# Second layer's first slots: projection banks, order of the FFN pieces and own tiles in two steps

## The diff under test

- Group 1's six projections go to banks 7, 3, 4, 5, 7 and 6 instead of bank 7 alone; each waits for the reader of the one before in its own bank, and the first transposes, the products with v and the first output transpose wait until the projections in their banks are read.
- The third FFN piece moves from slot 0 to slot 1 and each later one by one place; there are three pieces in the tail instead of two, and the last two run on VectorE. Up to slot 1 TensorE does the projections before the piece's sums; in slot 1 VectorE does a query's low part before the first combination.
- The FFN waits for pieces quarter by quarter, not for all twelve.
- The own tiles are selected in two steps, the first already beside layer 0's FFN, and their low part is computed before the first piece's threshold.

```diff
-FIRST_BANKS1 = (3, 0, 7, 4, 5, 1)
+FIRST_BANKS1 = (3, 0, 7, 4, 5, 1, 7, 3, 4, 5, 7, 6)
-PIECES_AT1 = (-5, -3, 0, 1, 3, 5, 7, 9, 11, 13, 15, 16)
-VECTOR_PIECES1 = (PIECES - 1,)
+PIECES_AT1 = (-5, -3, 1, 3, 5, 7, 9, 11, 13, 15, 16, 17)
+VECTOR_PIECES1 = (PIECES - 2, PIECES - 1)
 def part_bank1(s):
-    return FIRST_BANKS1[s] if s < 6 else 7
+    return FIRST_BANKS1[s] if s < len(FIRST_BANKS1) else 7
+def part_before1(s):
+    return max([t for t in range(s) if part_bank1(t) == part_bank1(s)], default=None)
+def parts_in1(bank):
+    return max([s + 1 for s in range(len(FIRST_BANKS1)) if FIRST_BANKS1[s] == bank])
 def sums_bank1(f):
-    return 6 if PIECES_AT1[f] <= 0 else 2
+    return 6 if PIECES_AT1[f] <= 1 else 2
...
@@ up_gate / down
+            if f.rms:
+                pe.wait_ge(a1.ffw, 3 * t + 2)
...
+            if f.rms:
+                pe.wait_ge(a1.ffw, 3 * t + 3)
@@ project1
-                if s >= 6:
-                    pe.wait_ge(a1.projread, s if s > 6 else FIRST_BANKS1.index(7) + 1)
+                if part_before1(s) is not None:
+                    pe.wait_ge(a1.projread, part_before1(s) + 1)
+                elif part_bank1(s) == 6:
+                    pe.wait_ge(a1.fstep, 2 * max(f for f in range(PIECES) if sums_bank1(f) == 6) + 1)
@@ transposes1
-                if n == 0:
-                    pe.wait_ge(a1.projread, 6)
+                if n < 2:
+                    pe.wait_ge(a1.projread, parts_in1(3 + n))
@@ pv1
-                pe.wait_ge(a1.projread, 6 * g + 6)
+                pe.wait_ge(a1.projread, max(6 * g + 6, parts_in1(5)))
@@ otrans1
+                else:
+                    pe.wait_ge(a1.projread, parts_in1(6))
@@ TensorE, the slots
-                if piece_at1(n) is not None:
+                if n > 1 and piece_at1(n) is not None:
                     ffn_sums1(piece_at1(n), n)
                 for s in parts_at1(n):
                     project1(s, 1 if s in FIRST_HALF1 else None)
+                if n <= 1 and piece_at1(n) is not None:
+                    ffn_sums1(piece_at1(n), n)
...
-            ffn_sums1(PIECES - 2, UNITS1 - 1)
+            ffn_sums1(PIECES - 3, UNITS1 - 1)
...
-            ffn_sums1(PIECES - 1, UNITS1 - 1)
+            ffn_sums1(PIECES - 2, UNITS1 - 1)
...
             oproj1(PAIRS1 - 3)
+            ffn_sums1(PIECES - 1, UNITS1 - 1)
...
-            pe.wait_ge(a1.ffw, PIECES)
             ffn_pe(pe, mm, f1)
@@ VectorE
+            def own_selected(hf):
+                first = hf == 0
+                dve.wait_ge(f0.norm[POST], 2 * hf + 2)
+                if hf:
+                    dve.wait_ge(s_own, 2)
+                for i in range(2):
+                    tile = (0, 3)[i] if first else (1, 2)[i]
+                    by = sel[:, tile % 2:tile % 2 + 1]
+                    if first:
+                        last = nc.vector.tensor_scalar(ytmp[:, i], y[:, tile], by, None, ALU.mult)
+                    else:
+                        last = nc.vector.scalar_tensor_tensor(yo[:, i], y[:, tile], by, ytmp[:, i], ALU.mult, ALU.add)
+                    last.then_inc(s_own, 1)
...
                     xt_low(dve, 0)
+                    own_selected(0)
...
-            own_selected()
+            own_selected(1)
             xt_low(dve, 1)
-            ffn_weights1(0)
             dve.wait_ge(s_ownh, 1)
             nc.vector.tensor_tensor(xoTl[:], half_bank(OWN_BANK), r(xoTh[:]), ALU.subtract).then_inc(s_ownl, 1)
+            ffn_weights1(0)
...
-                if 0 <= n - 2 < UNITS1:
+                if 1 <= n - 2 < UNITS1:
                     combined1(n - 2)
...
+                if n == 1:
+                    for s in parts_at1(n):
+                        part_low1(s)
+                    combined1(0)
                 if piece_at1(n) is not None:
                     ffn_weights1(piece_at1(n))
...
-                if n > 0:
+                if n > 1:
                     for s in parts_at1(n):
                         part_low1(s)
...
+            ffn_weights1(PIECES - 2)
+            y_added1(PAIRS1 - 3)
+            ffn_kept1(dve, nc.vector, PIECES - 2)
             ffn_weights1(PIECES - 1)
-            y_added1(PAIRS1 - 3)
+            y_added1(PAIRS1 - 2)
             ffn_kept1(dve, nc.vector, PIECES - 1)
-            y_added1(PAIRS1 - 2)
             y_added1(PAIRS1 - 1)
```

More of the change, by code:

```diff
@@ L1185, in own_transposed @@
             def own_transposed():
-                pe.wait_ge(s_own, 2)
+                pe.wait_ge(s_own, 4)
                 for c in range(NC):
@@ L1229, in scores1 @@
                     pe.wait_ge(a1.exp, n - 1)
-                if slot == 0 and n:
-                    pe.wait_ge(a1.fstep, 2 * sum(at < n for at in PIECES_AT1) - 1)
+                beside = [f for f in range(PIECES) if PIECES_AT1[f] < n and sums_bank1(f) == 2]
+                if slot == 0 and beside:
+                    pe.wait_ge(a1.fstep, 2 * beside[-1] + 1)
                 if n == 1:
@@ L1295, in ffn_sums1 @@
                     pe.wait_ge(f0.add, 2)
-                elif n:
+                elif sums_bank1(f) == 2:
                     pe.wait_ge(a1.exp, min(n, UNITS1))
@@ L1639, in _ @@
             o_squares1(PAIRS1 - 3)
-            ffn_magnitudes1(PIECES - 1)
+            ffn_magnitudes1(PIECES - 2)
             probs_copy1(UNITS1 - 3)
@@ L1644, in _ @@
             probs_copy1(UNITS1 - 2)
+            ffn_magnitudes1(PIECES - 1)
             probs_copy1(UNITS1 - 1)
@@ L1933, in _ @@
             normalize_second(dve, f0, POST, 1)
[L1936 to L1941, removed]
             def maxima1(n):
@@ L2038, in _ @@
             combined1(UNITS1 - 3)
-            ffn_weights1(PIECES - 2)
+            ffn_weights1(PIECES - 3)
             maxima1(UNITS1 - 1)
```

## What the kernel has to compute

```python
x = _layernorm(x + _L0_attn_ref(x, ...)); x = _layernorm(x + _L0_ffn_ref(x, ...))
x = _layernorm(x + _L1_attn_ref(x, ...)); x = _layernorm(x + _L1_ffn_ref(x, ...))

def _L1_attn_ref(...):                      # H=16, KV=8, D=128, causal
    qkv = hidden_states @ Wqkv_w.T + Wqkv_b
    ...
    p = p1 - lam * p2                       # two softmax maps per head
    o = jnp.einsum('bhqk,bkhe->bqhe', p, v)
    o = o * rms * subln_w * (1.0 - LAMBDA_INIT)
    return o.reshape(B, S, H * D) @ out_w.T + out_b

def ternary_quant(w_fp32, g=64):            # layer 1's FFN weights
    w_g = w_fp32.astype(jnp.bfloat16).reshape(-1, g)
    scale = jnp.clip(jnp.mean(jnp.abs(w_g), axis=-1, keepdims=True), 1e-08, None)
    return (jnp.clip(jnp.round(w_g / scale), -1, 1) * scale)...
```

## The kernel as it stood

| what | value |
|---|---|
| median of three runs | 331.44 us |
| the profiled execution's own time | 331.88 us |
| its span on the slowest core (core 7) | 330.1 us |
| spans of the eight cores | 325.1 to 330.1 us |
| TensorE busy | 300.0 us (91%) |
| VectorE / ScalarE / GpSimd busy | 218.1 / 199.6 / 190.2 us |
| chain of work that ended last, by engine | PE 62%, DVE 14%, issue 8%, ACT 6%, POOL 6% |
| mean granted clock, core 7 (slowest) and core 3 (fastest) | 0.972, 0.992 |
| last FFN piece on VectorE: threshold (2 operations), then 4 operations | 0.68 + 0.93 us, then 0.41 + 0.42 + 0.45 + 0.69 us |

### Profiler output for the unedited kernel

How to read it: one execution, slowest core, us unless ns; L and a number is a source line. 1 busy time by engine, 2 the same in 40 slices (tenths; PEclk the granted TensorE clock), 3 DMA queues, 4 the chain that set the end, 5 groups by cost and what they waited for, 6 DMA issues and landing times.

```text
span 330.1 us, 6178 instructions; the slowest of 8 cores (325.1 to 330.1 us)
## 1 busy us (share of the span) xinstructions
PE 300.0 (91%) x2208; PEld 256.8 (78%) x2208; DVE 218.1 (66%) x392; ACT 199.6 (60%) x486; POOL 190.2 (58%) x198
## 2 busy tenths in 40 slices
PE   8699988979999999989989979679999999888991
PEld 8666867858888878878789967667988988667881
DVE  1668963324397996534678869888797777684372
ACT  3375776649865655653455567458866847763460
POOL 0300085685475688992148448988956846884142
PEclk9899999979999999999999999799999999999995
DMA  5964239910312100006453202211102002000000
GB/s 134 260 196 144 65 65 280 320 39 8 108 34 79 32 3 2 0 3 201 185 191 96 97 0 64 66 63 34 34 0 66 0 1 66 1 1 2 2 0 32
DMA packets 13886, 24.53 MB, mean 74 GB/s; under 512 B 1952, under 2 KB 9248, under 8 KB 13728
## 3 DMA queue, kind: packets, MB, share of 16 engines
q1 hardware_dynamic: 13856, 24.14, 24.2%
HBM read 22.04 MB, written 0.26 MB: 68 GB/s over the span
## 4 chain that ended last, share of the span: by engine, by line
PE 62%; DVE 14%; issue 8%; ACT 6%; POOL 6%; DMA 2%; SPq 1%; POOLq 0%; ACTq 0%; DVEq 0%
PE ps L930 56%; PE ps L1067 3%; DMA rawk<-in_w0k 2%; DVE negm L1745 2%; POOL ql L855 1%; PE ps L1255 1%; DVE ftmp L1824 1%; PE ps L1277 1%; POOL fhl L569 1%; POOL swp L847 1%; DVE pT L1753 1%; POOL qf L848 1%; DVE yo L1993 1%; SPq L763 1%; PE ps L514 1%
## 5 line engine op out<-in xcount | busy, mean ns | idle before, releaser
L1745 DVE TENSOR_REDUCE negm<-ps 128x2 f32<-128x1024 f32 (+3 forms) x32 | 26.2, 820 | 36.5 <-PE ps L930 36.5
L847 POOL TENSOR_TENSOR swp<-swp,sinq 64x1024 f32<-64x1024 f32 x6 | 14.5, 2414 | 40.5 <-DVE qf L1807 26.1
L1426 ACT ACTIVATE E<-ps,negm 128x512 f32<-128x512 f32 (+3 forms) x64 | 33.2, 529 | 2.1 <-DVE negm L1745 1.8
L930 PE MATMUL ps<-kTh,qh 128*128 128x256 f32 (+2 forms) x64 | 24.2, 378 | 2.9 <-POOL ql L855 2.9
L930 PE MATMUL ps<-v,pT 128*128 128x256 f32 x96 | 23.4, 379 | 0.0
L1067 PE MATMUL ps<-ident,E 128*128 128x128 f32 x160 | 22.6, 273 | 0.0
L930 PE MATMUL ps<-pT,c 128*64 128x128 f32 x320 | 21.0, 276 | 1.7 <-DVE oT L1766 1.7
L855 POOL TENSOR_TENSOR ql<-qf,qh 128x1024 fp32r<-128x1024 f32 x6 | 14.2, 2368 | 12.7 <-ACT qh L1444 12.7
L569 POOL TENSOR_TENSOR fhl<-fhf,fhh 128x512 fp32r<-128x512 f32 x10 | 12.8, 1276 | 14.7 <-ACT fhh L634 14.7
L930 PE MATMUL ps<-kTl,qh 128*128 128x256 f32 (+2 forms) x64 | 20.9, 327 | 0.0
L930 PE MATMUL ps<-kTh,ql 128*128 128x256 f32 (+2 forms) x64 | 20.9, 327 | 0.0
(11 more groups left out here) (255 smaller groups left out, 1011.3 us busy)
## 6 DMA issues: line engine op xcount, KB each, us to landing
raw<-in_w1qkv SPq DMA_DIRECT2D x16, 256.0 KB, 3.3
wraw<-in_ffn SPq DMA_DIRECT2D x3, 1024.0 KB, 13.2
wraw<-in_ffn SPq DMA_DIRECT2D x1, 3072.0 KB, 12.4
rawqn<-in_w0qn SPq DMA_DIRECT2D x4, 512.0 KB, 4.5
rawo<-in_w0o SPq DMA_DIRECT2D x4, 512.0 KB, 4.7
wo<-in_w1o SPq DMA_DIRECT2D x4, 512.0 KB, 4.1
swp<-qf SPq DMA_DIRECT2D x12, 128.0 KB, 3.2
rawpe<-in_w0pe SPq DMA_DIRECT2D x4, 256.0 KB, 3.9
```

The costliest lines, as they stand in the source:

```text
L847: nc.gpsimd.tensor_tensor(w_, w_, sinq[64:128, :].unsqueeze(1).broadcast_to([64, 2, S]), ALU.mult).then_inc(s_rope_mul, 1)
L930: return nc.tensor.matmul(o, l, rr, start=start, stop=stop)
L1426: last = nc.scalar.activation(E0[:, n % 2, j, 0:kw(i)], o[:, 0:kw(i)], ACT.Exp, bias=negm[:, n % 4, j:j + 1], accum_out=lsum[:, n % 8, j:j ...
L1745: nc.vector.tensor_reduce(negm[:, n % 4, :], o[:, :, 0:kw(unit0(n)[1])], axis=AX.X, op=ALU.max, negate=True).then_inc(a0.negmax, 1)
```

## Expected

TensorE was taken to set the pace, with holes before about 220 us. 331.4 - 6.9 (5.4 waits + 1.5 clock) + 2.4 (new VectorE waits) + 0.2 (tail) = 327.1 us, between 324.9 and 329.9.

## Timing with the edit

Run time went down by 1.0%.

The changed kernel takes 328.84 us (median of four runs, 327.53 to 329.04) against 331.5 us before: a ratio of 0.9896, with a 95% interval of 0.9863 to 0.9928. (331.5 us is the median of the four executions of the kernel before that were timed with it.) The medians differ by 2.7 us, and their own ratio is 0.992; the interval, which is taken from the fast executions of both kernels alone, allows 2.4 to 4.5 us. The prediction was 327.1 us, within 324.9 to 329.9.

What follows compares the result with a forecast made beforehand.

Steps and rivals of the forecast that it cites:

- the clock that was to come back: Behind the 2.08 us hole, clock granted 0.76 in 210:215: 16 slowed 256-wide products, about 1.5 us that may come back.
- TensorE sets the pace, and slot 4 reached earlier moves the end with it: TensorE, busy without a gap from about 220 us on: whatever makes it reach that point earlier should move the end.
- the three waits for bank 7: TensorE's waits for low parts of group 1's key and query projections, 2.08, 0.47 and 1.73 us, expected to go.
- The first wait of 1.11 us, for a piece's signs: TensorE's wait for an FFN piece's signs, 1.11 us, expected to go with the projections ahead of the piece.
- 2.4 us for new waits: Allowance of about 2.4 us for new waits for VectorE, which keeps its low parts, maxima and combinations.
- The tail costs 0.2 us: Moved piece's 1.61 and 1.97 us fit VectorE's free 2.32 and 2.48 us before the last yo additions; 0.2 us risked.
- 3.0 us of waits: TensorE's four visible waits in the 25 us before 220 us, 5.4 us together, set against 2.4 us of new waits.

## Review

### Why the prediction was right in direction and range, and 1.7 us too low

Predicted were 327.1 us, measured 328.84 us (331.5 before): of a forecast gain of 4.4 us 2.7 came. The main cause of the gain is the banks: alone, without the rest of the change, they took the kernel to 329.62 us. What the forecast had too high is above all the clock that was to come back.

Layer 1's attention runs in 16 slots, one step of the pipeline each. Times "to slot 4" below run from VectorE's last operation on layer 0's result to its fifth maximum of layer 1's scores; "undisturbed" are the cores that show no stretch of low clock in between. The steps one by one:

- **TensorE sets the pace, and slot 4 reached earlier moves the end with it.** It held: from slot 4 to the end of attention 78.5 us before and after, so the 2.5 us made before slot 4 (35.2 to 32.7 us in undisturbed cores) arrive whole at the end.
- **With six banks the three waits for bank 7 lose their cause.** It held: before, each of group 1's projections waited until VectorE had read the one ahead of it in the same bank, and these waits are gone. The whole change without the banks took 330.93 us (ratio 0.9979), the kernel before with the banks alone 329.62 us (0.9943), all together 328.84 us (0.9896). Counted in undisturbed cores up to slot 4, the banks alone bring 1.2 us, the rest alone 0.4 us, both 2.5 us. So in undisturbed cores about 0.9 us is there only with both; that the moved piece makes it, by taking two operations from VectorE, which then ends TensorE's waits, fits the traces but was not tried with banks and piece alone. On the cores whose clock fell before, the banks alone bring more, 2.1 us up to slot 4 (36.2 to 34.0 us), because with them the clock fell on no core; there the banks (2.1 us) and the rest (0.7 us) add up to about the whole (2.7 us), and no gain is seen that needs both. With the banks and the new order but the piece left in its place the kernel even took 332.89 us (1.0046): the scores two slots on waited 3.3 us or more for VectorE to read the piece's sums, and in seven of eight cores the clock then fell.
- **The first wait of 1.11 us, for a piece's signs, goes too.** It went, and so did one of 0.66 us for the next piece's signs (0.9 us on some cores) that the prediction did not count. Up to group 1's first projection they brought nothing: it still started 11.6 us after VectorE's last operation on layer 0 (core 0), where it was 11.7 us before. It now waits 1.9 to 2.1 us for GpSimd's low part of the key columns, which queues behind the first piece, and that piece starts later because its threshold was put behind the own tiles' low part (4.9 us after the same start, 4.0 us before); the operation itself took 1.72 us instead of 1.29. The prediction left 2.4 us for new waits and named VectorE alone for them. On an undisturbed core (core 4) the new ones before slot 4 are 1.90 us for GpSimd, 0.55 us for VectorE's v (a value projection copied out) and 1.37 us for its reading of a piece's sums, 3.8 us together.
- **About 1.5 us of low clock may come back.** This is the term that failed, and it was also sized too high. In four cores before, slot 4 comes 1.0 us later than in the undisturbed ones, so 1.0 us was the most that could come back: the low clock stretched the products by about 1.5 us, but the next wait for VectorE, 0.91 us at full clock (core 0), was only 0.47 us behind them (core 7), and the prediction counted both. In four cores after, slot 4 comes 0.8 us later: 0.2 us came back. The hole behind which the clock falls was not removed but moved from 208.8 us (2.08 us long) to 200.1 us (1.90 us), and the 5 us behind it had a mean granted clock of 0.66. The banks alone had done it: with them and nothing else the longest holes there were 1.3 and 1.6 us, and no core's clock fell. It is the rest of the change that opened the new hole: without the banks it is there too, 1.9 to 2.1 us long, and in three of eight cores the clock fell behind it. TensorE: Matmul & The Clock Gate, Part 1, in the Trainium skill says that the gate follows how busy the array has just been; the traces agree, in that each drop looked at (mean granted 0.66 after the change, 0.69 and 0.50 in two of its variants) comes with a hole of 1.9 to 2.3 us. They also show that such a hole does not always bring one: four cores with the same hole kept the full clock.
- **The tail costs 0.2 us.** Measured 0.03 us (16.87 and 16.90 us from slot 15 to the end of attention); both last additions still had 1.26 and 0.52 us to spare.

The sum with measured terms, up to the end of attention: waits of TensorE before slot 4 went from 7.1 to 4.7 us (medians of eight cores), 2.4 us, the clock gave 0.2 us, the tail took 0.03 us, together 2.6 us, against 2.5 us measured directly (114.12 to 111.59 us from the same start to the end of attention). Forecast were 3.0 us of waits, 1.5 us of clock and 0.2 us for the tail. That the waits came out near the forecast is in part luck: more of them went than was counted, and more came.

The wait for VectorE's query part that the low clock partly absorbs, before the change, on core 0 at full clock; on core 7, behind the low clock, it is 0.47 us:

```profile
211.70 0.39 PE L930 MATMUL ps<-xoTh,w1h 128*128 128x256 f32 x1 [0.91 <-DVE ql L1980]
```

What keeps the gain from being larger is shown in part. Taking away the wait for GpSimd's columns by order alone did not help: with those columns computed first the wait was gone, but the kernel took 330.59 us (0.9961), as other VectorE operations were then stretched. What the traces show is that VectorE's chain is what TensorE waits for next, and that GpSimd's operations beside it stretch some of VectorE's. In the changed kernel the threshold fm took 1.59 us and w1l (VectorE's share of the weight columns' low part) 1.48 us, where they take 0.69 and 0.67 us with GpSimd idle:

```profile
197.25 1.59 DVE L2034 SCALAR_TENSOR_TENSOR fm<-fs,fa 128x512 bf16<-128x512 bf16 x1
...
200.14 1.48 DVE L1907 SCALAR_TENSOR_TENSOR w1l<-raw,w1h 128x512 fp32r<-128x512 f32 x1
...
211.16 0.70 DVE L2034 SCALAR_TENSOR_TENSOR fm<-fs,fa 128x512 bf16<-128x512 bf16 x1
```

```profile
197.12 1.16 POOL L730 TENSOR_TENSOR wug<-fm,fsg 128x512 bf16<-128x512 bf16 x1
198.25 1.72 POOL L892 TENSOR_TENSOR w1l<-raw,w1h 128x512 fp32r<-128x512 f32 x1
199.93 1.15 POOL L724 TENSOR_TENSOR fm<-fm,fs 128x512 bf16<-128x512 bf16 x1
201.16 1.48 POOL L726 TENSOR_TENSOR fm<-fm,fa 128x512 bf16<-128x512 bf16 x1
```

These are VectorE's and GpSimd's timelines on core 7: the first fm and w1l run while GpSimd works, the last fm while it is idle. Before the change the same two took less on this core:

```profile
199.51 1.10 DVE L2002 SCALAR_TENSOR_TENSOR fm<-fs,fa 128x512 bf16<-128x512 bf16 x1
...
201.92 0.67 DVE L1885 SCALAR_TENSOR_TENSOR w1l<-raw,w1h 128x512 fp32r<-128x512 f32 x1
```

That is why slot 0 comes 0.4 us later after the change than before (13.64 and 13.23 us): VectorE was 0.9 us ahead at group 0's first query part and then lost 1.3 us in these two. With three of four GpSimd operations left out for two pieces, VectorE's own work unchanged, slot 4 came 1.70 us earlier in four of eight cores; in the other four one such collision was left, and with the low clock behind it slot 4 came 1.0 us later than in the changed kernel's undisturbed cores, so the kernel's time (328.37 us) hardly moved. That run also brings GpSimd's columns earlier, so the 1.70 us are for both effects together.

Open remains why some cores keep the clock behind the same hole, and what the moved piece and the own tiles in two steps are each worth by themselves; they were not tried alone.

### What to carry to other kernels

Buffers that free a fast engine pay only as far as the engine that reads them keeps up: look at what the reader is doing in the freed time, and consider moving side work out of it together with the buffers, as part of the gain can need both. When a change closes holes, do not book the clock's recovery unless no hole of that length is left or newly made in the stretch, and price it by the difference between cores that show the drop and cores that don't, since later waits absorb part of it. Before moving GpSimd work, look at which VectorE operations with two SBUF inputs will then run beside it.

### What the runs showed of the hardware

VectorE operations with two tensor inputs in SBUF were often stretched while GpSimd worked: w1l from 0.67 to 1.48 and 1.78 us, fm from 0.69 to 1.59 us, the 256-wide combination p from 0.48 to 1.53 us. Operations with an input in PSUM kept their length beside the same GpSimd work: kl 0.73 to 0.75 us, v 0.67 to 0.69 us, fs 0.67 to 0.68 us, negm 0.67 to 0.69 us. The GPSIMD Engine Reference of the Trainium skill, section Specifications, says that GpSimd shares its SBUF interfaces with VectorE, with contention for instructions with two SBUF inputs or in a two-port mode; the rows agree for the first kind, and no run here shows the second.

When two such operations start together, either engine can be the one that is stretched: 0.68 us on VectorE with 1.84 us on GpSimd in four cores, or 1.78 us with 1.28 us in the other four, in the kernel with GpSimd's work on two pieces cut.

Between these two groups of cores a difference of 1.1 us on VectorE became one of 2.67 us at slot 4 (30.98 and 33.65 us), with the low clock behind the longer hole (2.07 us against 0.97 us).
